# A selective-scan layer: dt folded into the exponents, two VectorE operations taken to ScalarE, and a regrouped Y

### Which function is being tuned?

```python
dt = jax.nn.softplus(zxbcdt[..., D_INNER + CONV_DIM:] + dt_bias)
...
dA = jnp.transpose(dtc * A.reshape(NGROUPS, HG), (0, 3, 4, 1, 2))
dA_cs = jnp.cumsum(dA, axis=-1)
seg = dA_cs[..., :, None] - dA_cs[..., None, :]
Lmat = jnp.where(tri, jnp.exp(seg), 0.0)
xdt = xc * dtc[..., None]
CB = jnp.einsum('bclgn,bcsgn->bcgls', Cc, Bc)
Y_diag = jnp.einsum('bcgls,bgHcls,bcsgHp->bclgHp', CB, Lmat, xdt)
decay_states = jnp.exp(dA_cs[..., -1:] - dA_cs)
states = jnp.einsum('bcsgn,bgHcs,bcsgHp->bcgHpn', Bc, decay_states, xdt)
...
Y_off = jnp.einsum('bclgn,bcgHpn,bgHcl->bclgHp', Cc, prev, jnp.exp(dA_cs))
y = (Y_diag + Y_off).reshape(b, l, NHEADS, HEADDIM) + x * D_skip[None, None, :, None]
y = y.reshape(b, l, D_INNER)
y = y * jax.nn.silu(z)
...
x = x + ga * _L0_attn_ref(h, ...)
h = _layernorm(x, axis=-1) * (1 + cb) + sb
```

### What was edited?

- In the last block of the projection VectorE also makes max(dt, TINY), TINY being 1e-37, and ScalarE its logarithm. `place_sums` adds log dt to the column side of the exponents (log dt - sum where it was -sum) and to the sums that become `left`, the decay to the chunk's end. So M and `left` hold dt, and x is used unscaled. The cap of M goes from 1.0 to HUGE, 3e38.
- The product of the turned x and dt on VectorE (`weigh_x`) is gone; ScalarE copies the turned x from PSUM instead (`keep_x`).
- Centring x1 (`centre`) goes from VectorE, where it stood between the two halves of the gating, to the end of ScalarE's pass. For it GpSimd makes -mean/deviation in two more operations on one column.
- In Y TensorE did transpose, head, head for each of eight tiles; now all eight transposes come first, then all 16 heads.

```diff
@@ -488,6 +490,7 @@
                                              op0=ALU.mult, op1=ALU.mult).then_inc(sem("dA_made"), 1)
+                    dve.tensor_scalar(t1, flat_dt, TINY, None, ALU.max).then_inc(sem("dt_floored"), 1)
                     dve.wait_ge(sem("dA_made"), 1)
@@ -495,10 +498,13 @@
                     sums = turn_bank[0][:, 0:NC].rearrange("p (c h) -> p c h", h=NH)
+                    dve.wait_ge(sem("dt_logged"), 1)
+                    log_dt = ln.rearrange("p (c h) -> p c h", h=NH)
                     for lo in (0, 32):
                         dve.tensor_copy(by_row[:, :, lo:lo + NCH], sums.rearrange("p c h -> p h c"))
-                        ins = dve.tensor_scalar(by_col[:, :, lo + NH:lo + 2 * NH], sums, -1.0, None, ALU.mult)
-                    ins.then_inc(sem("sums_placed"), 1)
+                        dve.tensor_tensor(by_col[:, :, lo + NH:lo + 2 * NH], log_dt, sums, ALU.subtract)
+                    ends = turn_bank[0][:, NC:2 * NC]
+                    dve.tensor_tensor(ends, ends, ln, ALU.add).then_inc(sem("sums_placed"), 1)
 
@@ -661,6 +667,9 @@
                                        .then_inc(sem(f"wo_loaded{t % 3}"), 16)
+                        if not has_next and j == 13:
+                            act.wait_ge(sem("dt_floored"), 1)
+                            act.activation(ln, t1, ACT.Ln).then_inc(sem("dt_logged"), 1)
                         if not has_next and j >= 15:
@@ -964,8 +975,14 @@
                         .then_inc(sem("x1_rstd"), 1)
-                    pool.wait_ge(sem("x1_rstd"), c * 2 + 1)
+                    pool.wait_ge(sem("x1_rstd"), c * 4 + 1)
+                    pool.tensor_tensor(offset[:, r:r + 1], zero[:, :], mv[:, r, 0:1], ALU.subtract)\
+                        .then_inc(sem("x1_rstd"), 1)
+                    pool.wait_ge(sem("x1_rstd"), c * 4 + 2)
                     pool.tensor_tensor(rstd[:, r:r + 1], rstd[:, r:r + 1], neghalf[:, 0:1], ALU.pow)\
+                        .then_inc(sem("x1_rstd"), 1)
+                    pool.wait_ge(sem("x1_rstd"), c * 4 + 3)
+                    pool.tensor_tensor(offset[:, r:r + 1], offset[:, r:r + 1], rstd[:, r:r + 1], ALU.mult)\
                         .then_inc(sem("x1_rstd"), 1)
@@ -975,11 +992,11 @@
 
-                    pool.wait_ge(sem("x_weighed"), c + 1)
+                    pool.wait_ge(sem("x_kept"), c + 1)
                     if not (isinstance(c, int) and c == 0):
...
                     pool.tensor_tensor(xdl[:, :].rearrange("p (h d) -> p h d", h=NH),
-                                       xdt[:, r, :].rearrange("p (h d) -> p h d", h=NH),
+                                       xtok[:, r, :].rearrange("p (h d) -> p h d", h=NH),
                                        by_head(chunk_cols(mx.left, c), HD), ALU.mult).then_inc(sem("left_weighed"), 1)
@@ -1010,6 +1027,7 @@
 
+                pool.memset(zero[:, :], 0.0)
                 pick_columns(0, 0)
@@ -1033,16 +1051,9 @@
                         m = M[:, r, 4 * g:4 * g + 4, :]
-                        dve.scalar_tensor_tensor(out=m, in0=m, scalar=1.0,
+                        dve.scalar_tensor_tensor(out=m, in0=m, scalar=HUGE,
                                                  in1=cbm[:, :].unsqueeze(1).broadcast_to([P, 4, P]),
                                                  op0=ALU.min, op1=ALU.mult).then_inc(sem("M_ready"), 1)
-
-                def weigh_x(c, r):
-
-                    dve.wait_ge(sem("x_turned"), c + 1)
-                    dve.tensor_tensor(xdt[:, r, :].rearrange("p (h d) -> p h d", h=NH),
-                                      pair_flat.rearrange("p (h d) -> p h d", h=NH),
-                                      by_head(chunk_cols(dt, c), HD), ALU.mult).then_inc(sem("x_weighed"), 1)
 
@@ -1065,8 +1076,6 @@
                         split_g(c - 2, r)
-                    if nxt:
-                        weigh_x(c + 1, 1 - r)
                     if prev:
@@ -1089,8 +1098,6 @@
                                                 ALU.mult)
-                        if half == 0 and prev:
-                            centre(c - 1, 1 - r)
                     ins.then_inc(sem("gated"), 1)
@@ -1116,11 +1123,6 @@
                     dve.bn_aggr(mv[:, r, :], stats[:, :]).then_inc(sem("x1_step"), 1)
-
-                def centre(c, r):
-                    dve.wait_ge(sem("x1_rstd"), c * 2 + 2)
-                    dve.tensor_scalar(xn[:, :], x1[:, r, :], mv[:, r, 0:1], rstd[:, r:r + 1],
-                                      ALU.subtract, ALU.mult).then_inc(sem("x1_centred"), 1)
 
@@ -1138,7 +1140,6 @@
                 mask_cb(0)
-                weigh_x(0, 0)
                 mask_decay(0, 0, range(4))
@@ -1147,7 +1148,6 @@
                 deviation(NCH - 1, 1)
-                centre(NCH - 1, 1)
                 split_g(NCH - 1, 1)
@@ -1157,6 +1157,19 @@
                                        ACT.Exp).then_inc(sem("seg_exp"), 1)
+
+                def keep_x(c, r):
+
+                    act.wait_ge(sem("x_turned"), c + 1)
+                    act.activation(xtok[:, r, :], pair_flat, ACT.Copy).then_inc(sem("x_kept"), 1)
+
+                def centre(c, r):
+
+                    act.wait_ge(sem("x1_rstd"), c * 4 + 4)
+                    if not (isinstance(c, int) and c == 0):
+                        act.wait_ge(sem("x1_turned"), c)
+                    act.activation(xn[:, :], x1[:, r, :], ACT.Identity, bias=offset[:, r:r + 1], scale=rstd[:, r:r + 1])\
+                       .then_inc(sem("x1_centred"), 1)
 
@@ -1201,15 +1214,20 @@
                     if nxt:
+                        keep_x(c + 1, 1 - r)
                         keep_b(c + 1)
+                    if prev:
+                        centre(c - 1, 1 - r)
 
                 decay(0, 0, range(4))
+                keep_x(0, 0)
                 keep_b(0)
...
                 high_g(NCH - 2, 0)
+                centre(NCH - 1, 1)
                 modulate_g(NCH - 1, 1)
@@ -1267,7 +1285,7 @@
 
-                    pe.wait_ge(sem("x_weighed"), c + 1)
+                    pe.wait_ge(sem("x_kept"), c + 1)
                     pe.wait_ge(sem("state_made"), c + 1)
@@ -1303,13 +1321,13 @@
                     for t in range(CT):
-                        y_t = y_flat[:, t * P:(t + 1) * P]
-                        pe.transpose(y_t, yoff[:, t * P:(t + 1) * P], ident[:, :])
-                        for half in range(2):
-                            h = 2 * t + half
-                            ins = pe.matmul(y_t[half * HD:(half + 1) * HD, :], xdt[:, r, h * HD:(h + 1) * HD],
-                                             M[:, r, h, :], start=False, stop=True, skip_group_check=True)
-                        if t in (CT // 2 - 1, CT - 1):
+                        pe.matmul(y_flat[:, t * P:(t + 1) * P], yoff[:, t * P:(t + 1) * P], ident[:, :],
+                                  is_transpose=True, start=(t % (CT // 2) == 0), stop=True, skip_group_check=True)
+                    for h in range(NH):
+                        y_h_rows = y_flat[(h % 2) * HD:(h % 2 + 1) * HD, h // 2 * P:(h // 2 + 1) * P]
+                        ins = pe.matmul(y_h_rows, xtok[:, r, h * HD:(h + 1) * HD], M[:, r, h, :],
+                                        start=False, stop=True, skip_group_check=True)
+                        if h in (NH // 2 - 1, NH - 1):
                             ins.then_inc(sem("y_summed"), 1)
```

More of the change, by code:

```diff
@@ L40 @@
 EPS = 1e-5
+TINY = 1e-37
+HUGE = 3e38
 BARRED = -float(2 ** 100)
@@ L823, in scan_stage @@
         btok = sb("btok", [P, P])
-        xdt = sb("xdt", [P, 2, DI])
+        xtok = sb("xtok", [P, 2, DI])
         xdl = sb("xdl", [P, DI])
@@ L840, in scan_stage @@
         rstd = sb("rstd_s", [P, 2])
+        offset = sb("offset", [P, 2])
+        zero = sb("zero", [P, 1])
         xn = sb("xn_s", [P, D])
```

### What did one profiled run look like?

The page is one execution under the profiler, slowest core; times in us unless marked ns, Lnnn a source line. Parts: engine busy times, 40 slices in busy tenths (PEclk is TensorE's granted clock), DMA queues, the critical chain, the costliest instruction groups (busy, mean ns, idle before and its releaser), DMA issues. The chain is left out here.

```text
span 1181.1 us, 14728 instructions
## 1 busy us (share of the span) xinstructions
PE 1083.3 (92%) x4886; PEld 820.9 (70%) x4886; DVE 839.5 (71%) x1144; ACT 371.2 (31%) x646; POOL 185.1 (16%) x174
## 2 busy tenths in 40 slices
PE   5999999995798898988985989999999999999998
PEld 2767888874365555555553878888888888888886
DVE  4865957595689999898983665757677684857575
ACT  3442534255122324242413232323223232323221
POOL 1100000401435344444441000000000000000000
PEclk8999999997799999999997989999999999999999
DMA  5661423244223333333373320301136140302001
GB/s 191 216 202 45 140 66 107 59 128 133 82 84 115 112 111 115 111 115 111 93 212 132 137 72 1 99 8 55 52 89 195 51 162 0 107 0 88 1 1 72
DMA packets 74926, 114.25 MB, mean 97 GB/s; under 512 B 5200, under 2 KB 46160, under 8 KB 74896
## 3 DMA queue, kind: packets, MB, share of 16 engines
q1 hardware_dynamic: 65632, 87.66, 23.3%
q0 software_dynamic: 8544, 24.91, 6.6%
q10 hardware_dynamic: 720, 1.31, 0.4%
HBM read 78.20 MB, written 35.65 MB: 96 GB/s over the span
## 5 line engine op out<-in xcount | busy, mean ns | idle before, releaser
L77 PE MATMUL ps<-gT_h,gu_h 128*128 128x512 f32 x512 | 201.3, 393 | 10.3 <-DVE gu_l L1463 6.8
L78 PE MATMUL ps<-gT_l,gu_h 128*128 128x512 f32 x512 | 200.8, 392 | 0.0
L79 PE MATMUL ps<-gT_h,gu_l 128*128 128x512 f32 x512 | 200.6, 392 | 0.0
L1531 DVE TENSOR_TENSOR hid<-sg,ps 128x512 f32<-128x512 f32 x64 | 43.8, 686 | 143.7 <-PE ps L79 94.1
L77 PE MATMUL ps<-hT_h,win_h 128*128 128x512 f32 (+1 forms) x304 | 125.1, 412 | 6.4 <-ACT xraw L615 3.5
L78 PE MATMUL ps<-hT_l,win_h 128*128 128x512 f32 (+1 forms) x304 | 122.3, 402 | 0.0
L79 PE MATMUL ps<-hT_h,win_l 128*128 128x512 f32 (+1 forms) x304 | 121.0, 398 | 0.0
L77 PEld LDWEIGHTS ps<-gT_h,gu_h 128*128 128x128 f32 x512 | 97.1, 190 | 31.4 <-issue 7.1
L79 PEld LDWEIGHTS ps<-gT_h,gu_l 128*128 128x128 f32 x512 | 97.1, 190 | 20.4
L78 PEld LDWEIGHTS ps<-gT_l,gu_h 128*128 128x128 f32 x512 | 97.2, 190 | 20.2
L77 PE MATMUL ps<-dn_h,hs_h 128*128 128x512 f32 x256 | 100.0, 391 | 2.0 <-DVE hs_l L1513 2.0
(11 more groups left out here) (183 smaller groups left out, 1938.9 us busy)
## 6 DMA issues: line engine op xcount, KB each, us to landing
xz_scratch<-stage SPq DMA_DIRECT2D x72, 256.0 KB, 2.3
ffn_raw<-w_gu SPq DMA_DIRECT2D x32, 512.0 KB, 3.2
xz<-xz_scratch SPq DMA_DIRECT2D x16, 640.0 KB, 4.4
xz<-xz_scratch SPq DMA_DIRECT2D x16, 512.0 KB, 3.6
ffn_raw<-w_down SPq DMA_DIRECT2D x16, 512.0 KB, 4.4
win_raw<-w_in SPq DMA_DIRECT2D x8, 580.0 KB, 4.8
xblk<-x POOLq DMA_DIRECT2D x4, 1024.0 KB, 7.4
wm<-w_mod POOLq DMA_DIRECT2D x4, 1024.0 KB, 6.3
```

The costliest lines, as they stand in the source:

```text
L77: pe.matmul(out, lh, rh, start=(start and i == 0), stop=False)
L78: pe.matmul(out, lh, rl, start=False, stop=False)
L79: last = pe.matmul(out, ll, rh, start=False, stop=(stop and i == n - 1))
L1531: dve.tensor_tensor(hid[:, j, :], sg[:, j % 2, :], up_bank[j % 2], ALU.mult)\
```

### How long did it take before?

| | |
|---|---|
| time, median of 3 executions | 1184.83 us (1184.02 to 1186.48) |
| the profiled execution's own time | 1182.72 us, its span 1181.1 us |
| TensorE busy over the span | 1083.3 us (92%) |
| VectorE busy | 839.5 us (71%) |
| ScalarE busy | 371.2 us (31%) |
| GpSimd busy | 185.1 us (16%) |
| scan, stretch 470 to 540 us: TensorE, VectorE, ScalarE, GpSimd busy | 61.44, 62.77, 18.73, 30.79 us of 70 |
| granted TensorE clock in that stretch | 1.00 |

### Faster or slower?

New time over old: 0.9724, so faster.

| | before | after |
|---|---|---|
| time, median | 1185.51 us (4 runs, 1184.02 to 1186.48) | 1152.49 us (4 runs, 1152.04 to 1153.79) |
| ratio after to before | | 0.9724, 95% interval 0.9708 to 0.9740 |
| the profiled execution's own time, its span | 1182.72, 1181.1 us | 1152.52, 1150.5 us |
| VectorE, ScalarE, GpSimd busy over the span | 839.5, 371.2, 185.1 us | 797.8, 403.8, 200.0 us |
| TensorE busy over the span | 1083.3 us | 1048.1 us |

What follows compares the result with a forecast made beforehand. Bound: the scan's 16 passes of 20.07 us, a ring through TensorE's output projection, Y and off product and VectorE's long run. 2.5 less 0.6 keeps 1.9 us per pass, about 30 us; 1 us allowed for the logarithm: 1155 us, range 1141 to 1169.

Steps and rivals of the forecast that it cites:

- Centring took 2.12 us because it ended only after GpSimd's xdl: On VectorE before the gating's second half: centring x1 outlasts GpSimd's xdl, taking 2.12 us; on idle ScalarE it is free.
- Y shrinks from 5.0 to between 2.6 and 4.0 us: Y on TensorE: grouped transposes 1.0 us, eight head pairs at 0.37 to 0.20 us each; ends 1.0 to 2.4 us sooner.
- The scaled off product can begin about 2.5 us sooner: VectorE's scaled off product in each scan pass: starts about 2.5 us sooner with centring moved and Y grouped.
- 0.6 us per pass are taken back by new collisions, 1.9 us are kept: Gating's second product, low part of y and first masks collide with GpSimd's large products: 0.6 us back, 1.9 us kept per pass.
- GpSimd's two more small operations are a cost, since its products come later: GpSimd before faded and xdl, which begin at the same distance from the state update: two added operations, collisions costing 0.6 us.
- The product with dt lies beside the output projection and gives nothing: VectorE in a pass: dropping the product with dt, about 1.2 us beside the output projection, gives nothing.
- The logarithm costs 1 us: Before the scan: 1 us allowed for the logarithm.
- The way to the other side: the state update comes to wait for xdl: State update waits for GpSimd's later xdl and collisions lengthen VectorE's run: pass 0.3 us longer, kernel 1190 us; chance of slower 0.04.

### Why was the prediction right?

**The outcome and its main cause.** The time was forecast at 1155 us and measured at 1152.49, 33.0 us under before. The main cause is the order in which VectorE's gating and GpSimd's two large products (faded, the state times its decay, and xdl, the turned x times the decay to the chunk's end) come to run. In the kernel before two VectorE operations ahead of the scaled off product (the part of Y that comes from the state, times its decays) started just behind a GpSimd product and lasted until it was over; in the changed one only one does. Before, the gating's first product lasted 1.80 us under faded, centring x1 2.12 us under xdl, and the second half of the gating stood behind both. Three parts of the change undo that together. Grouped Y brings the gating's first product forward (from 7.01 to 6.54 us behind the state update, or from 7.17 to 6.70, passes taking turns). GpSimd's two added column operations, needed only because centring moved, bring faded back (from 6.37 to 7.23 us, or from 6.60 to 7.39). So the first product runs ahead of faded, in 0.69 us. And with centring on ScalarE nothing of VectorE's is left to meet xdl before the scaled off product; the second product still waits for faded (1.81 us where it took 0.69).

With grouped Y and moved centring and nothing else the kernel took 1157.69 us, with grouped Y alone 1183.06 and with centring moved alone 1175.88, beside 1185.65 for the kernel before. In the two single ones the first product still started behind faded, by 0.09 to 0.18 and by 0.03 to 0.12 us, and was held up; with both it started 0.7 us ahead. That it is the order and not the work is shown by a run that only added a wait: with grouped Y and GpSimd's products held back until VectorE had centred x1, the kernel took 1166.65 us, 16.4 less than without the wait, and centring 0.54 us instead of 2.12. Some 5.6 us of the 16.4 are four long passes of the run without the wait, behind spells in which TensorE had a lower clock; 11.7 us are the steady passes, 0.9 us each.

The Trainium skill, page "SBUF — State Buffer", section "Who interferes with whom", says that a VectorE instruction with two SBUF inputs contends with a GpSimd instruction that reads SBUF, and "Issue order, not op shape, decides who blocks." The traces agree: the gating's product took 0.69 us ahead of faded, and 1.67 to 2.42 us in every pass of every run in which it started 0.03 to 3.1 us behind faded, that is while faded or xdl ran. The adding of the skip part, with one input in PSUM, took 0.68 us even under xdl (with centring moved alone, at 457.04 us). Centring isn't of the quoted form, since it has one large input; that it too waited for xdl is what the rows of before show.

**Step by step.**

- "Centring took 2.12 us because it ended only after GpSimd's xdl": right. It ended 0.28 us after xdl, and took 0.54 us when it ran ahead. That the gating's first product, too, was held up (1.80 us under faded) the prediction didn't say, and this part of the main cause it missed.
- "Y shrinks from 5.0 to between 2.6 and 4.0 us": right, 2.86 us, near the better end: 0.97 us of transposes and 0.24 us per pair of heads (1.89 / 8). Before the heads the 0.17 us of issue idle is seen once, where it stood before each transpose.
- "The scaled off product can begin about 2.5 us sooner": right in size, 2.58 us on the mean of 13 passes (2.41 between the two shown), but partly by luck. The prediction set 2.5 us without saying how its two parts make it up, 2.12 us of centring and 1.0 to 2.4 us of Y; neither part is worth much alone (2.6 us for Y and 9.8 us for centring, of 28.0 for both). The gating's first product itself came only 0.47 us sooner (6.54 us behind the state update instead of 7.01); most of the rest is VectorE's waiting that ended.
- "0.6 us per pass are taken back by new collisions, 1.9 us are kept": the collisions are there but were sized too small. 1.03 us are given back (8.94 us from the scaled off product to the next state update instead of 7.91). Two masks of M took 2.67 us instead of 1.29 beside GpSimd's product for the skip part, the low part of y 1.72 us instead of 2.00. A pass keeps 1.55 us (20.17 to 18.62), over 13 passes 20.2 us.
- "GpSimd's two more small operations are a cost, since its products come later": wrong in sign, and wrong in that faded would start at the same distance from the state update: it started 7.23 or 7.39 us behind it, where it had been 6.37 or 6.60. With these two left out the kernel took 1163.01 us, 10.5 more than the changed kernel. Their delay is what lets the gating's first product start ahead of faded.
- "The product with dt lies beside the output projection and gives nothing": right for the 13 passes (20.21 us with the product gone and nothing else changed, 20.17 before; 18.63 and 18.62 us with the product kept and gone beside the other parts), wrong at the opening of the scan. There it held back the first masks, which then ran beside GpSimd's products for 7.59 us instead of 2.50. With that product put back and the logarithm gone the changed kernel took 1157.69 us, 5.2 more.
- "The logarithm costs 1 us": near, 1.6 us in the two profiles compared. VectorE enters the scan 1.6 us later, having waited for it; the three profiles with the logarithm have that point at 291.4 to 291.5 us, and the five without it at 288.3 to 290.2 us, so the figure is good to about a microsecond.
- "The way to the other side: the state update comes to wait for xdl": it didn't come. TensorE's product for the state did wait 2.07 us for xdl, but was over at 467.57, 5.0 us before VectorE's state update, which started right behind its masks.

So the sum came out close because errors met. Against the 1.9 us kept in each of 16 passes less 1 us for the logarithm, 29.4 us, the traces have 20.2 us in 13 passes (4.5 less than set), 2.9 and 3.4 us in the first and the last pass (2.5 more than set), 3.3 us net at the opening and 0.8 us at the end that weren't counted, and no gain for the sixteenth pass: 30.6 us. Centring and Y as the two parts that pay, the 2.5 us up to the scaled off product and the taking back of some of it were forecast; the loss and gain at the opening, and the order at faded, were not.

### What carries over to other kernels?

Where VectorE and GpSimd both work on SBUF, look in the timeline at who starts first by tenths of a microsecond: here a VectorE product with both inputs in SBUF that started just behind a long GpSimd one lasted until that was over (1.80 us instead of 0.69). Such a case isn't read from busy time, and removing one of two such obstacles can pay little while both together pay more than the two gains added (28.0 us against 2.6 and 9.8); a wait that holds the long operation back can be a gain. And look at the first and last passes of a loop by themselves, since other things stand beside each other there.

### What did the runs show that I had not expected?

A wait of 1.5 us added to GpSimd made a kernel 16.4 us faster, some 11 us of it by the order alone, and leaving out two operations of 0.19 and 0.45 us per pass made one 10.5 us slower; I had written both down as theories only after reading the first traces, not in the prediction. The contention goes both ways: xdl took 2.35 us in the passes, where a VectorE operation that had waited for faded ran on into it, and 1.90 us at the opening of the changed kernel's scan, where none did. And in the profile of the kernel with grouped Y alone TensorE, after a stretch of 4 us in which it was busy for 1.65, was granted 0.57 of its clock over the next 8 us, mostly 1.2 and not 2.4 GHz; the pass behind that, and three others like it, took 21.5 to 22.1 us instead of 20.05 or 20.28. So a shorter Y that leads into a wait can cost clock besides gaining nothing.
